# Four units of W side by side in the head of a conditioned feed-forward kernel, and its last down steps bank by bank

## What was changed

In the head of the first half's first block, four units are fed at once: W arrives not as whole units but as four slices of K of units 0 to 3 (256 columns of each unit, runs of 1 KB in memory), begun by ScalarE's queue ahead of its first instruction, while SyncE begins x. PE goes slice by slice through four banks, then unit 4 alone, and only then adds the adapter to all five. Units 4 and 5 get banks of their own. The adapter's B is loaded behind unit 5, which waits for the third slice to be used. At the end, the last three down steps are done bank by bank, each bank is added to the residual as it ends, and the last bank in two halves, whose stores are begun by two queues.

```diff
+AHEAD_SLOTS = (0, 1, 2, 4)
+AHEAD = len(AHEAD_SLOTS)
+SLICE = D // AHEAD
+NEXT_UNIT = ({2: 6, 4: 7, 6: 8, 7: 9}, {m: m + 2 for m in range(KT)})
+AHEAD_END = (1, 2, 0, 3)
+AFTER_BANKS = (4, 0)
+NEXT_CHUNK = ({1: 1, 3: 2, 5: 3}, {2: 0, 3: 1, 4: 2, 5: 3})
+BANKWISE = 3
...
 # sync
             sp.dma_start(bcol[:, :], bias).then_inc(bias_in, 16)
             load_x(0, 0, 0)
-            load_w(0, 0)
...
                     load_a(h, 0)
                     load_x(h, 0, 2)
                     load_x(h, 0, 3)
-                    load_w(h, 1)
-                    load_w(h, 2)
+                    load_w(h, 4)
+                    sp.wait_ge(u_lo, 3)
+                    load_w(h, 5)
                     load_b(h, 0)
...
             for m in range(4):
+                cols = slice(0, NT) if m < 3 else slice(0, BT)
                 sp.wait_ge(evicted, 7 * 4 + m + 1)
                 q = (mh * 4 + m) * NT
-                sp.dma_start(out[h * 2 + n, :, q:q + NT], outgo[:, m, :]).then_inc(end_out[m], 16)
+                sp.dma_start(out[h * 2 + n, :, q:q + NT][:, cols], outgo[:, m, cols]).then_inc(end_out[m], 16)
...
 # scalar
+            def load_slices(c):
+                act.dma_start(w_raw(c).rearrange("p (u q) -> p u q", u=AHEAD),
+                             wT[0:AHEAD, :, c * SLICE:(c + 1) * SLICE].rearrange("u p q -> p u q"))\
+                    .then_inc(w_in[w_stage(c)], 16)
+            for c in range(AHEAD):
+                load_slices(c)
             act.wait_ge(zeroed, 2)
...
+            def round_slices(c):
+                act.wait_ge(w_in[w_stage(c)], 16)
+                (some, one), (raw_some, raw_one) = slices(0, c), raw_slices(c)
+                act.activation(some, raw_some, ACT.Copy)
+                copy(one, raw_one, u_hi)
...
-            round_x(0, 0, 0)
-            round_unit(0, 0)
-            round_x(0, 0, 1)
-            round_a(0, 0)
-            round_x(0, 0, 2)
-            round_x(0, 0, 3)
-            round_unit(0, 1)
-            round_b(0, 0)
+            for c in range(AHEAD):
+                round_x(0, 0, c)
+                round_slices(c)
+                if c == 1:
+                    round_a(0, 0)
             for h in range(HALVES):
                 evac_lora(h, 0)
+                if h == 0:
+                    round_unit(0, AHEAD)
+                    round_b(0, 0)
+                    round_unit(0, AHEAD + 1)
+                    round_x(0, 1, 0)
                 act.wait_ge(bias_in, 16)
                 for m in range(KT):
-                    round_unit(h, m + 2)
+                    if m in NEXT_UNIT[h]:
+                        round_unit(h, NEXT_UNIT[h][m])
                     evac(h, 0, m)
-                    if m in (2, 3, 4, 5):
-                        round_x(h, 1, m - 2)
+                    if m in NEXT_CHUNK[h]:
+                        round_x(h, 1, NEXT_CHUNK[h][m])
...
 # vector: the same order with low_x, low_slices, low_unit, low_b; and at the end
             for m in range(4):
-                evict(7, m)
+                dve.wait_ge(xr_in, 8 * 16)
+                dve.wait_ge(end_mm, m + 1)
+                for b in range(1 if m < 3 else 2):
+                    cols = slice(0, NT) if m < 3 else slice(b * BT, (b + 1) * BT)
+                    dve.tensor_tensor(outgo[:, m, cols], outgo[:, m, cols], ps[:, DOWN_BANKS[1][m], cols], ALU.add)\
+                        .then_inc(evicted, 1)
...
 # tensor
+                    if h == 0 and n == 0:
+                        for c in range(4):
+                            pe.wait_ge(x_lo, c + 1)
+                            if c == 3:
+                                lora_in(0, 3).then_inc(lora_mm, 1)
+                            pe.wait_ge(u_lo, c + 1)
+                            for m in AHEAD_END:
+                                i = unit_chunk(0, m, 0, c)
+                                if c == 3:
+                                    i.then_inc(ahead_mm, 1)
+                            if c == 1:
+                                pe.wait_ge(a_lo, 1)
+                                lora_in(0, 0)
+                            elif c == 2:
+                                lora_in(0, 1)
+                                lora_in(0, 2)
+                        side = AHEAD + 1
+                        unit_may_start(0, AHEAD)
+                        for c in range(4):
+                            unit_chunk(0, AHEAD, 0, c)
+                        pe.wait_ge(b_lo, 2)
...
                     pe.wait_ge(lh_lo, (h * 2 + n + 1) * 2)
-                    lora_out(u, n).then_inc(c_mm, 1)
-                    lora_out(u + 1, n).then_inc(c_mm, 1)
-                    for m in range(2, KT):
+                    for m in range(side):
+                        lora_out(h, u + m, n).then_inc(c_mm, 1)
+                    for m in range(side, KT):
...
-            for t in range(STEPS):
+            for t in range(STEPS - BANKWISE):
...
+            for m in range(4):
+                for t in range(STEPS - BANKWISE, STEPS):
+                    if m == 0:
+                        pe.wait_ge(k_lo, t + 1)
+                    i = down_step(t, m, False, t == STEPS - 1)
+                i.then_inc(end_mm, 1)
```

More of the change, by code:

```diff
@@ L138, in unit, with cond_bank @@
     return h * HALF_UNITS + n * KT + m
+def cond_bank(h, u):
+    if h == 0 and AHEAD <= u < AHEAD + len(AFTER_BANKS):
+        return AFTER_BANKS[u - AHEAD]
+    return COND_BANKS[u % 4]
 def place(j, i):
@@ L226, in build @@
         o_out = [sem(f"o_out{i}") for i in range(2)]
-        end_out = [sem(f"end_out{i}") for i in range(4)]
+        end_out = [sem(f"end_out{i}") for i in range(5)]
         zeroed = sem("zeroed")
@@ L251, in build @@
         lora_mm, c_mm, p_mm = sem("lora_mm"), sem("c_mm"), sem("p_mm")
-        k_mm = sem("k_mm")
+        end_mm = sem("end_mm")
+        k_mm, ahead_mm = sem("k_mm"), sem("ahead_mm")
         block = ctx.enter_context(nc.Block())
@@ L300, in w_landed, with unit_slot, slices, raw_slices @@
             return (h * per_half + (u - 2) // 3 + 1 if u > 1 else h + 1) * 16
-        def unit_slot(u):
-            return u % UNIT_SLOTS
+        def unit_slot(h, u):
+            return AHEAD_SLOTS[u] if h == 0 and u < AHEAD else u % UNIT_SLOTS
+        def slices(part, c):
+            q0 = part * D + c * SLICE
+            return Wr[:, 0:AHEAD - 1, q0:q0 + SLICE], Wr[:, AHEAD_SLOTS[-1], q0:q0 + SLICE]
+        def raw_slices(c):
+            a = w_raw(c).rearrange("p (u q) -> p u q", u=AHEAD)
+            return a[:, 0:AHEAD - 1, :], a[:, AHEAD - 1, :]
         def ring(s, part, q0, q1):
@@ L472, in _ @@
                     sp.wait_ge(hf_done, event(0, PAIRS, 3))
-                load_w(h, 3)
-                load_w(h, 4)
-                if h > 0:
+                    load_w(h, 3)
+                    load_w(h, 4)
                     inner_stored(0, KP)
@@ L478, in _ @@
                 load_x(h, 1, 0)
-                sp.wait_ge(u_lo, unit(h, 0, 2) + 1)
-                load_w(h, 5)
+                if h > 0:
+                    sp.wait_ge(u_lo, unit(h, 0, 2) + 1)
+                    load_w(h, 5)
                 load_x(h, 1, 1)
@@ L488, in _ @@
                 load_a(h, 1)
+                sp.wait_ge(u_lo, unit(h, 0, 4) + 1)
+                load_w(h, 7)
                 sp.wait_ge(x_lo, h * 8 + 5)
                 load_x(h, 1, 2)
-                sp.wait_ge(u_lo, unit(h, 0, 4) + 1)
-                load_w(h, 7)
                 load_gate_up(1, 1)
@@ L590, in _ @@
             for m in range(4):
+                cols = slice(0, NT) if m < 3 else slice(0, BT)
                 sp.wait_ge(evicted, 7 * 4 + m + 1)
                 q = (mh * 4 + m) * NT
-                sp.dma_start(out[h * 2 + n, :, q:q + NT], outgo[:, m, :]).then_inc(end_out[m], 16)
-            for m in range(4):
+                sp.dma_start(out[h * 2 + n, :, q:q + NT][:, cols], outgo[:, m, cols]).then_inc(end_out[m], 16)
+            for m in range(5):
                 sp.wait_ge(end_out[m], 16)
@@ L616, in round_x @@
                 copy(x_part(n, c)[0], x_raw(n, c), x_hi)
+            def round_slices(c):
[3 more added lines that the diff above has]
+                copy(one, raw_one, u_hi)
             def round_unit(h, u):
                 act.wait_ge(w_in[w_stage(u)], w_landed(h, u))
-                if u >= UNIT_SLOTS:
+                if h == 0 and u < AHEAD + len(AFTER_BANKS):
+                    act.wait_ge(ahead_mm, AHEAD_END.index(u % UNIT_SLOTS) + 1)
+                elif u >= UNIT_SLOTS:
                     act.wait_ge(c_mm, h * HALF_UNITS + u - UNIT_SLOTS + 1)
-                elif h > 0:
+                else:
                     act.wait_ge(p_mm, last(h - 1, ("P5", "P3", "P2")[u]))
-                copy(ring(unit_slot(u), 0, 0, D), w_raw(u), u_hi)
+                copy(ring(unit_slot(h, u), 0, 0, D), w_raw(u), u_hi)
             def round_a(h, n):
@@ L652, in evac @@
                 s = (B11, B21)[m // MB] if n == 0 else B22
```

(96 more changed lines are left out.)

## What the kernel has to compute

```python
# x (8, 256, 1024) float32; adapters of rank 16, 32 slots; ffn: hidden 1024, inner 2752, int4 codes in groups of 64
base_out = einsum('bti,oi->bto', x, W) + b
lora_h = einsum('bti,bir->btr', x, lora_As[adapter_mapping])
c = base_out + einsum('btr,bro->bto', lora_h, lora_Bs[adapter_mapping]) * 2.0
g = einsum('bsh,ih->bsi', c, dequantize(gate))
u = einsum('bsh,ih->bsi', c, dequantize(up))
out = x + einsum('bsi,hi->bsh', silu(g) * u, dequantize(down))
```

## The kernel as it stood

| | before |
|---|---|
| median of 3 runs (lowest to highest) | 1469.83 us (1469.45 to 1471.25) |
| the profiled execution, its span, mean granted clock | 1469.82 us, 1468.0 us, 0.995 |
| PE busy, DVE busy, ACT busy | 1450.3 us (99%), 1111.2 us (76%), 537.1 us (37%) |
| chain that ended last | PE 97%, DMA 1%, SPq 1% |
| PE busy in 10 to 15 us, granted clock | 0.47 us, 0.85 |
| PE busy in 15 to 20 us, granted clock | 4.45 us, 0.50 |
| PE busy in 30 to 40 us, granted clock | 4.04 us, 0.70 |
| PE busy in 1460 to 1468 us, granted clock | 2.66 us, 0.97 |
| DMA from 20 to 25 us, from 42 to 44 us | 193 GB/s, 404 GB/s |

### One profiled run, no edit

The page is one execution under the profiler, slowest core; times in us unless marked ns, Lnnn a source line. Parts: engine busy times, 40 slices in busy tenths (PEclk is TensorE's granted clock), DMA queues, the critical chain, the costliest instruction groups (busy, mean ns, idle before and its releaser), DMA issues.

```text
span 1468.0 us, 16990 instructions
## 1 busy us (share of the span) xinstructions
PE 1450.3 (99%) x6454; PEld 1201.6 (82%) x6454; DVE 1111.2 (76%) x1333; ACT 537.1 (37%) x789; POOL 1.4 (0%) x6
## 2 busy tenths in 40 slices
PE   6999999999999999999999999999999999999998
PEld 5888888888888888888888888888888888888886
DVE  2678999888888557799988888887888964455542
ACT  3435333333333344353333333332333343434321
POOL 0000000000000000000000000000000000000000
PEclk8999999999999999999999999999999999999999
DMA  6721222222222447302322222233574553335553
GB/s 176 204 83 33 79 79 95 86 93 94 94 93 94 160 150 221 101 1 87 106 94 88 79 81 84 93 130 109 186 250 146 173 172 95 100 94 160 177 185 115
DMA packets 74945, 174.00 MB, mean 119 GB/s; under 512 B 8464, under 2 KB 9488, under 8 KB 73840
## 3 DMA queue, kind: packets, MB, share of 16 engines
q1 hardware_dynamic: 50672, 125.20, 27.9%
q10 hardware_dynamic: 24192, 47.72, 8.9%
HBM read 124.13 MB, written 48.76 MB: 118 GB/s over the span
## 4 chain that ended last, share of the span: by engine, by line
PE 97%; DMA 1%; SPq 1%; ACT 0%; issue 0%; DVE 0%; DVEq 0%
PE ps L1543 19%; PE ps L1544 19%; PE ps L1545 19%; PE ps L1669 10%; PE ps L1670 10%; PE ps L1668 10%; PE ps L1515 4%; PE ps L1516 4%; PE ps L1517 4%; DMA t2f<-loraB 1%; SPq L463 1%; PE ps L1522 0%; PE ps L1506 0%; PE ps L1507 0%; ACT Wr L611 0%
## 5 line engine op out<-in xcount | busy, mean ns | idle before, releaser
L1543 PE MATMUL ps<-T,Wr 128*128 128x512 f32 x1208 | 469.9, 389 | 0.0
L1544 PE MATMUL ps<-T,Wr 128*128 128x512 f32 x1208 | 469.9, 389 | 0.0
L1545 PE MATMUL ps<-T,Wr 128*128 128x512 f32 x1208 | 469.9, 389 | 0.0
L1545 PEld LDWEIGHTS ps<-T,Wr 128*128 128x128 f32 x1208 | 226.8, 188 | 47.1
L1543 PEld LDWEIGHTS ps<-T,Wr 128*128 128x128 f32 x1208 | 226.8, 188 | 46.9
L1544 PEld LDWEIGHTS ps<-T,Wr 128*128 128x128 f32 x1208 | 226.8, 188 | 46.9
L611 ACT ACTIVATE Wr<-buf 128x1024 fp32r<-128x1024 f32 (+1 forms) x157 | 159.3, 1020 | 221.8 <-PE ps L1545 170.0
L1668 PE MATMUL ps<-Wr,T 128*128 128x512 f32 x616 | 239.6, 389 | 0.0
L1669 PE MATMUL ps<-Wr,T 128*128 128x512 f32 x616 | 239.6, 389 | 0.0
L1670 PE MATMUL ps<-Wr,T 128*128 128x512 f32 x616 | 239.6, 389 | 0.0
L981 DVE TENSOR_TENSOR Wr<-land,Wr 128x512 fp32r<-128x512 f32 x154 | 106.0, 690 | 144.2 <-ACT Wr L611 144.0
(11 more groups left out here) (106 smaller groups left out, 1207.2 us busy)
## 6 DMA issues: line engine op xcount, KB each, us to landing
land<-hsp SPq DMA_DIRECT2D x154, 256.0 KB, 2.8
raw<-guq SPq DMA_DIRECT2D x44, 512.0 KB, 4.0
hsp<-t2f ACTq DMA_DIRECT2D x88, 256.0 KB, 3.1
hsp<-zz ACTq DMA_DIRECT2D x66, 256.0 KB, 2.7
sz<-gusz SPq DMA_DIRECT2D x44, 256.0 KB, 4.4
zz<-wT SPq DMA_DIRECT2D x18, 512.0 KB, 5.4
outgo<-xT SPq DMA_DIRECT2D x8, 1024.0 KB, 5.1
outT<-outgo ACTq DMA_DIRECT2D x14, 512.0 KB, 3.8
```

Of the source, the lines that this page charges most:

```text
L1543: pe.matmul(o, wh, th, start=(first and k == 0), stop=False, skip_group_check=True)
L1544: pe.matmul(o, wh, tl, start=False, stop=False, skip_group_check=True)
L1545: i = pe.matmul(o, wl, th, start=False, stop=(k == MB - 1), skip_group_check=True)
```

## Measured

Faster: a run takes 0.52% less time than it did.

| | before | after |
|---|---|---|
| median (lowest to highest), 5 runs each | 1470.03 us (1469.45 to 1472.04) | 1462.22 us (1461.72 to 1464.85) |
| profiled span | 1468.0 us | 1460.4 us |
| first matmul of the first unit | 8.94 us | 9.69 us |
| adapter of units 8 and 9 added, end | 89.26 us | 83.85 us |
| end of the last matmul | 1462.67 us | 1457.26 us |

The ratio is 0.9948, with a 95% interval of 0.9934 to 0.9962: the kernel is 7.8 us faster, within the range and short of the forecast. The two traces split this without a rest. After the adapter of units 8 and 9 is added the change is 5.4 us ahead (89.26 - 83.85), and at the last matmul it is still 5.4 us ahead (1462.67 - 1457.26): nothing is gained or lost in the 1370 us between. The end brings 2.2 us more; with it the spans differ by 7.6.

What follows compares the result with a forecast made beforehand. TensorE was taken to bound the kernel, except in the head and behind its last matmul. Sum: 1469.8 - 9.5 (head) - 1.6 (end) = 1458.7 us; predicted 1458.5 us, range 1453 to 1463.5.

Steps and rivals of the forecast that it cites:

- 9.5 us gained in the head: Head, first eight units: 16 us of waits saved, less 6.5 us for a new wait at unit 8's W.
- This term of the sum: Start of second block: TensorE waits 5 us for unit 8's W, with half clock behind it, some 6.5 us in all.
- The step that was off: Second load of adapter B begins near 45.5 us, unit 8's W arrives near 61, TensorE starts near 63.3.
- The first block would end near 58 us: First block, eight units: start near 9.2 us plus 49.0 us of TensorE work, without the earlier waits.
- The forecast for the end: Behind the last matmul: additions fall from 2.48 to about 0.8 us; with 0.1 lost on rounding, 1.6 us gained.
- The rival: Head: slow 1 KB pieces of W delay x, TensorE waits at each slice at half clock, 1474 us; slower given 0.03.

## Afterwards

### Why the prediction was right in direction and range, and 3.5 us short of the gain it named

The forecast was 1458.5 us (1453 to 1463.5): 9.5 us gained in the head, 1.6 at the end. The change took the kernel from 1470.03 to 1462.22 us. The traces give 5.4 us to the head and 2.2 to the end.

**Main cause of the gain.** The head before kept TensorE idle for 5.1 us, until adapter A was ready, whose load stands behind the register loads, and for 5.7 us, until adapter B was, and at half clock behind both pauses; of the time to the end of the first block, 74.0 us, only 49 were work. With four units fed per tile of x, and A's products moved behind the second tile, it had enough work to cover both: it was busy for all of 10 to 20 us at full clock, where it had been busy for 4.9 of these 10 us with the clock at 0.50 in the second half, and the first block ended at 61.0 us, 13.0 us earlier. The loads did not get faster: adapter A came 2.6 us later than before, the third tile of x 1.9, adapter B 6.7, and still the longest pause left was 1.0 us. This is read from the two traces. No run took the order of the products, the slices and the order of the loads apart. That the end adds its part by itself was tested: with the end alone changed, the kernel took 1468.9 us against 1470.5, and the time behind the last matmul fell from 5.3 to 3.1 us.

**What took 7.6 of these 13.0 us back.** The forecast had this step: the second block's first W (unit 8) stands behind the second load of adapter B, and TensorE would wait for it. W came at 63.4 us. TensorE began at 65.8, after 4.8 us of idling, and worked at 1.2 GHz until 71.65 us. The work up to the adapter's sum then took 17.6 us, where it had taken 14.8 before, so 2.8 us were lost behind the pause. This term of the sum was put at 6.5 us and measured 7.6. The forecast took the slowness of the load of B as it found it; the runs show what makes it slow. It is written as 8 copies of 16 rows, and its outer dimension of 8 keeps the rate low. With rows and copies turned in that one load (16 outside, 8 inside, same rows and bytes) the kernel took 1455.4 us, 6.8 us less, and the pause was 0.9 us without a fall of the clock. With 128 different rows in one dimension it took 1456.1 us. With 128 different rows, but 8 outside, it took 1462.1 us again, at 184 to 203 GB/s against 410. So neither the repeated rows nor the volume makes this pause. These three kernels are for measuring only: they put other rows than the reference's on the partitions of that block's B. The turned load was still slower than the one of 128 different rows (242 to 269 GB/s from 50 to 56 us, and W 11.6 us after its begin, not 9.7), and the runs leave open why; the kernel's time doesn't show it, as VectorE came to this W only later, at 59.8 and 60.7 us.

The Trainium skill, page "DMA: Bandwidth & Descriptors", section "Rules for kernel authors", says that an outermost dimension of size c < 16, "e.g. a leading zero-stride broadcast of c copies", confines the whole DMA to at most c engines. By that rule 8 copies outside mean at most 8 engines, which gives, as an estimate, half the rate. The traces agree on that: DMA share 0.50 at 187 GB/s from 60 to 63 us in the changed kernel, 410 GB/s with 128 rows outside. With 16 outside, for which the rule allows all 16 engines, they show 242 to 269 GB/s from 50 to 56 us and 377 behind it: well short of 410 at first, and above the 216 to 187 that the changed kernel had from 54 to 63.

**The step that was off.** The forecast let the second load of adapter B begin near 45.5 us and TensorE begin unit 8 at 63.3. They began at 47.6 and 65.8. The time from this load to the use of W was as forecast, 15.8 us against 15.5; its start had slipped. That is 2.5 of the 4.1 us missing in the head (9.5 forecast, 5.4 measured). Another 1.3 are the half clock behind the pause, put at 1.5 us and measured at 2.8, and 0.3 are rounding in the sum.

The slip can be followed back through the trace. The third tile of x was begun at 15.07 us, not at 13.14 as before. The first load of B is held until the third slice is rounded, and began at 23.11. B was rounded from 38.85 on, and VectorE then worked without a pause from 39.95 to 47.14, when it finished the tile of x whose end lets the queue go on to the next tile of x and to the second load of B. The late third tile goes back to the register loads, for which the forecast had no extra time: the first pair of them took 4.56 and 1.83 us, where it had been 3.51 and 0.47, and the later three pairs were the same in both. That W's slices on their way cause this is argued from its place in time only; no run took them away.

"The first block would end near 58 us" failed too, by 2.8 us. The parts, by the traces: the first matmul came at 9.69 us, not 9.2 (0.5); the third slice kept TensorE waiting for 1.0; adapter B for 0.3 (idle from 42.06 to 42.36); and the sum had left out the products that add the adapter to two of the eight units (0.5). Half a microsecond is unexplained. By itself this miss cost nothing: unit 8 began 1.3 us after VectorE took up its W at 64.48, so a block that ended at 58 with this W unchanged would only have waited longer.

**A step that held.** The forecast for the end, one addition in two halves left behind the last matmul and 1.6 us gained, was 0.6 us too careful: the additions left take 0.75 us, as named, and 5.3 us fell to 3.1. The additions give 1.7 of these 2.2 us. The rest came behind them, from the last addition to the end of the span (2.75 us before, 2.3 after), where the last stores are half as large and begun by two queues; which of the two does it was not tested.

**The rival** said that the 1 KB pieces of W would come so slowly that TensorE waits at each slice at half clock, 1474 us. No such wait came, and no half clock in the first block; x did come later, its first tile rounded at 6.02 us and not at 5.12. With 2 MB of such pieces and 1 MB of x on their way, the first 15 us needed no wait longer than 0.6 us, and the clock stayed full until 61 us.

**Moving the load instead** was tried as well: with W of that unit begun ahead of adapter B the kernel took 1459.2 us (1455.6 to 1461.1). Of the 6.4 us expected, 3.1 came by the medians and 5.0 by the ratios to the kernel before. In the profiled execution, the slowest of the four, the tiles of x beside it came up to 3.3 us later and VectorE reached that W only at 63.1 us. The spread of 5.5 us over four runs is not explained.

### What to carry to other kernels

When a stage is made to start earlier, look at once at the next load that the queue holds for the stage behind it: its wait had slack before, and a pause there costs twice, once idle and once at half clock. A load that lags behind others of its size deserves a look at its shape before its place in the queue: turning its two dimensions gave 6.8 us here, moving its neighbour gave 3 to 5. The turned load puts the rows on other partitions, so a kernel that is to keep its result has to change what reads them. Work that can be interleaved over several accumulators covers a late input without any faster load.

### What the runs showed of the hardware that was not expected

- Two loads of 512 KB with an outer dimension of 8 held the queue at 184 to 203 GB/s with 128 different rows, and at 216 to 187 with 16 rows read eight times. With 128 different rows in one dimension it moved 410 GB/s, with 16 rows outside and 8 copies inside 242 to 269 and then 377, and W of unit 8, queued behind, was ready 6.4 and 5.4 us earlier. How to see it in a profile: the rate falls to about half some 4 us after these loads are begun, while the mean share of the DMA engines still reads 1.0 with other loads queued beside them (194 GB/s); the share falls to 0.50 to 0.51 at the same rate only at the end.
- A pause of TensorE of 0.9 to 1.2 us (the third slice, unit 8 with either of the two faster loads) left the granted clock at 1.00; pauses of 4.1 to 5.7 us, the two of the kernel before among them, were followed by 0.50.
- A register load from memory took 4.56 us while 3 MB were on their way and 3.51 with 1.5 MB, against 0.83 to 0.85 for the later ones of its kind.
